# Slot tables by one-hot products on TensorE in place of indirect transfers, and the first expert's weights loaded in the last iterations

## The diff under test

The tables in DRAM, their initial stores, the scatters and the loads are gone. VectorE splits each slot number into its low 7 bits and the rest, and makes a one-hot row of 128 and one of 64 for it, the latter times the token's number plus one. A product of the two on TensorE, summed over the batch's tokens, is a table of 128 x 64 slots, which VectorE adds to a running table; the product of batch b is made in the next iteration, ahead of the ranks, and the last one after the iterations. The selection works on this table directly. The first expert's weights are loaded at the end of iteration 16 and halved (`weights(0, 0)` on ScalarE and VectorE) at the head of iteration 17; the second's are loaded after the gates are stored.

```diff
+        def pe_slots(pe, o):
+
+            for a in range(2):
+                for t in range(TT):
+                    last = pe.matmul(o[:, a * NI:(a + 1) * NI], hot_lo[:, t, a, :], hot_hi[:, t, a, :],
+                                     start=t == 0, stop=t == TT - 1)
+            return last
...
             wait_dense(pe, "ranks", i)
+            o = dense("ranks")
+            if has(b - 1):
+                pe.wait_ge(slots_ready, b)
+                pe_slots(pe, o[:, P:P + 2 * NI])
             pe.wait_ge(masks_ready, b + 1)
...
-            pe.wait_ge(ids_sel, 1)
-            pe.transpose(Dn[0][:, 0:NI], tabf[:, 0, :], ident[0:NI, 0:NI])
-            pe.transpose(Dn[0][:, NI:2 * NI], tabf[:, 1, :], ident[0:NI, 0:NI]).then_inc(idsT_full, 1)
+            pe.wait_ge(slots_ready, B)
+            pe_slots(pe, Dn[0][:, 0:2 * NI]).then_inc(slots_full, 1)
...
             def body(i):
+                if is_late(i - 1):
+                    weights(0, 0)
...
-            act.wait_ge(ids_ready, 1)
-            weights(0, 0)
             xtf(0, 0)
...
                     dve.wait_ge(masks_ready, b + 1)
+                    if has(b - 1):
+                        dve.tensor_tensor(slot_ids[:, :, :], slot_ids[:, :, :],
+                                          dense("ranks")[:, P:P + 2 * NI].rearrange("p (a n) -> p a n", a=2), ALU.add)
...
-                    if not first(b):
-                        dve.wait_ge(scattered, b * 64)
-                    link(dve.tensor_copy(tok_i[:, :], tok_f[:, :]))
-                    link(dve.tensor_scalar(tok_f[:, :], tok_f[:, :], float(S), None, ALU.add))
-                    dve.tensor_copy(slot_u[:, :, :], slot[:, :, :]).then_inc(slots_ready, 1)
+                    link(dve.tensor_copy(slot_u[:, :, :], slot[:, :, :]))
+                    dve.tensor_scalar(slot_lohi[:, 0, :, :], slot_u[:, :, :], P - 1, None, ALU.bitwise_and)
+                    link(dve.tensor_scalar(slot_lohi[:, 1, :, :], slot_u[:, :, :], 7, None, ALU.logical_shift_right))
+                    link(dve.tensor_copy(slot_at[:, :, :, :], slot_lohi[:, :, :, :]))
+                    for t in range(TT):
+                        for a in range(2):
+                            dve.tensor_scalar(hot_lo[:, t, a, :], count_up[:, :], slot_at[:, 0, t, a:a + 1], None, ALU.is_equal)
+                            last = dve.tensor_scalar(hot_hi[:, t, a, :], count_up[:, 0:NI], slot_at[:, 1, t, a:a + 1],
+                                                     tok_f[:, t:t + 1], ALU.is_equal, ALU.mult)
+                    last.then_inc(slots_ready, 1)
...
-            link = Chain(dve, b_link, 27, 0)
-            dve.wait_ge(ld_tab, 16)
-            dve.wait_ge(ld_tab2, 16)
-            dve.wait_ge(pool_b, 3)
+            link = Chain(dve, b_link, 25, 0)
             dve.wait_ge(cnt_full, 1)
             link(dve.tensor_copy(cnt[:, :], Dn[1][:, 0:16]))
...
+            dve.wait_ge(slots_full, 1)
+            link(dve.tensor_tensor(slot_ids[:, :, :], slot_ids[:, :, :],
+                                   Dn[0][:, 0:2 * NI].rearrange("p (a n) -> p a n", a=2), ALU.add))
+            link(dve.tensor_tensor(ids_f[:, :], slot_ids[:, 0, :], slot_ids[:, 1, :], ALU.subtract))
+            link(dve.tensor_tensor(ids_f[:, :], ids_f[:, :], first_own[:, :], ALU.mult))
+            link(dve.tensor_tensor(ids_f[:, :], ids_f[:, :], slot_ids[:, 1, :], ALU.add))
...
-            weights(0, 0)
             xt_split(0, 0)
             gates()
...
-                scatter(i - 3)
                 norm_p(i, 7)
...
+                if is_late(i):
+                    sp.wait_ge(*is_full("v11", B - 1))
+                    load_w(0)
...
-            sp.wait_ge(scattered, B * 64)
             sp.wait_ge(cnt_full, 1)
-            for a in range(2):
-                sp.dma_start(tabs[:, a, :], slot_d[a].rearrange("(n p) a -> n (p a)", p=P))\
-                    .then_inc((ld_tab, ld_tab2)[a], 16)
+            sp.wait_ge(slots_full, 1)
...
-            load_expert(0, 0)
-            load_expert(1, 1)
+            load_b(0, 0)
+            load_b(1, 1)
             sp.wait_ge(gates_ready, 1)
             sp.dma_start(gates_d.rearrange("(p c) a -> p (c a)", p=P), gate[:, :, :].rearrange("p c j -> p (c j)"))\
                 .then_inc(gates_stored, 16)
+            load_w(1)
```

More of the change, by code:

```diff
@@ L65, in xattn_moe @@
     qk_d = [nc.dram_tensor(f"self_{n}_rows", (H, 3, SD, S), F32).ap() for n in "qk"]
-    slot_d = [nc.dram_tensor(f"slot_tokens_{j}", (E * C, 1), I32).ap() for j in range(2)]
     whole = ExitStack()
@@ L89, in xattn_moe @@
         g2c, b2c = keep("g2c", [P, KD]), keep("b2c", [P, KD])
+        NI = E * C // P
+        count_up, slot_pos, spare_id = keep("count_up", [P, P]), keep("slot_pos", [P, NI]), keep("spare_id", [P, NI])
+        slot_ids = keep("slot_ids", [P, 2, NI])
         part_a = ExitStack()
@@ L130, in xattn_moe @@
         my = OY[:, 1, :]
-        spare_ids, no_ids = (OY[:, k, 0:E * C // P].bitcast(I32) for k in range(2))
         by_tile = sa("by_tile", [P, 4, TT])
@@ L143, in xattn_moe @@
         slot, oob = L2[:, :, 0:2], L2[:, :, 2:4]
-        slot_u = sa("slot_u", [P, TT, 2], U32)
-        tok_i = sa("tok_i", [P, TT], I32)
+        slot_u = sa("slot_u", [P, TT, 2], I32)
+        slot_lohi, slot_at = sa("slot_lohi", [P, 2, TT, 2], I32), sa("slot_at", [P, 2, TT, 2])
+        hot_lo, hot_hi = sa("hot_lo", [P, TT, 2, P]), sa("hot_hi", [P, TT, 2, NI])
         part_a.close()
@@ L154, in xattn_moe @@
         w1s, w2s = sc("w1s", [P, KD, F]), sc("w2s", [P, FT, D])
-        W1 = [(sc(f"W1h{k}", [P, KD, F], F32R), sc(f"W1l{k}", [P, KD, F], F32R)) for k in range(2)]
-        W2 = [(sc(f"W2h{k}", [P, FT, D], F32R), sc(f"W2l{k}", [P, FT, D], F32R)) for k in range(2)]
+        W1, W2 = [], []
+        for k in range(2):
+            W1.append((sc(f"W1h{k}", [P, KD, F], F32R), sc(f"W1l{k}", [P, KD, F], F32R)))
+            W2.append((sc(f"W2h{k}", [P, FT, D], F32R), sc(f"W2l{k}", [P, FT, D], F32R)))
         b1e = [sc(f"b1e{k}", [P, FT]) for k in range(2)]
@@ L168, in xattn_moe @@
         Ra = sc("route_all", [P, B, TT, 16])
[L169 to L172, removed]
+        first_own, ids_f, ids_m = (sc(n, [P, NI]) for n in ("first_own", "ids_f", "ids_m"))
         cnt = sc("cnt", [P, 2 * E])
@@ L186, in xattn_moe @@
         pool_consts, pool_rest = sem("pool_consts"), sem("pool_rest")
-        zeroed = [sem("table0_zeroed"), sem("table1_spare")]
-        spare_zeroed, spare_ready = sem("spare_zeroed"), sem("spare_ready")
+        spare_zeroed = sem("spare_zeroed")
         bias_full, bias_ready = sem("bias_full"), sem("bias_ready")
@@ L214, in xattn_moe @@
         slots_ready = sem("slots_ready")
-        scattered = sem("scattered")
         def split(src, w):
@@ L275, in iterations, with is_late @@
                 body(i)
+        def is_late(i):
+            return isinstance(i, int) and i == B
         def has(b):
@@ L609, in pe_ranks @@
             mm = [M[:, t, :, :].rearrange("p a e -> p (a e)") for t in range(TT)]
-            o = dense("ranks")
             pe.matmul(o[:, 0:16], upper[:, :], mm[0], start=True, stop=False)
@@ L628, in pe_biases @@
             last.then_inc(bias_full, 1)
-        cnt_full, idsT_full = sem("cnt_full"), sem("idsT_full")
-        xt_hi, pool_link, pool_b2, ld_tab2 = (sem(n) for n in (
-            "xt_hi", "pool_link", "pool_b2", "ld_tab2"))
+        cnt_full, slots_full = sem("cnt_full"), sem("slots_full")
+        xt_hi, pool_link = sem("xt_hi"), sem("pool_link")
         ld_b1, ld_b2 = [sem(f"ld_b1_{k}") for k in range(2)], [sem(f"ld_b2_{k}") for k in range(2)]
@@ L644, in xattn_moe @@
         y_added = [sem(f"y_added{k}") for k in range(2)]
-        b_link, ids_sel, ids_ready, pool_b = sem("b_link"), sem("ids_sel"), sem("ids_ready"), sem("pool_b")
-        ld_route, ld_tab = sem("ld_route"), sem("ld_tab")
+        b_link, ids_ready = sem("b_link"), sem("ids_ready")
+        ld_route = sem("ld_route")
         exb_in, exb = sem("exb_in"), sem("exb")
@@ L873, in neg_y @@
                 act.wait_ge(negy_full, i - 1)
-                if first(i - 2):
-                    for s in zeroed:
-                        act.wait_ge(s, 16)
                 act.activation(my[0:H, :].bitcast(F32R), Sn[0][0:H, 0:S], ACT.Copy).then_inc(scores_free[0], 1)
@@ L957, in P3aT, with weights @@
                 act.activation(O2T[:, :, :], bank(dense("P3aT")), ACT.Copy).then_inc(dense_free[dbank["P3aT"]], 1)
+            def weights(e, e2):
+                act.wait_ge(ld_w1, e * 16 + 16)
+                if not first(e, 2):
+                    act.wait_ge(m1_full, (e - 1) * 16)
+                act.activation(W1[e2][0][:, :, :], w1s[:, :, :], ACT.Copy).then_inc(we_hi, 1)
+                act.wait_ge(ld_w2, e * 16 + 16)
+                if not first(e, 2):
+                    act.wait_ge(m2_full, (e - 1) * 4)
+                act.activation(W2[e2][0][:, :, :], w2s[:, :, :], ACT.Copy).then_inc(we_hi, 1)
             split_hi([0])
```

(104 more changed lines are left out.)

## What the kernel has to compute

```python
top1 = jnp.argmax(probs, axis=-1)
top2 = jnp.argmax(jnp.where(m1 > 0, -jnp.inf, logits), axis=-1)
loc1 = jnp.cumsum(m1, axis=0) - 1.0
loc2 = jnp.cumsum(m2, axis=0) - 1.0 + m1.sum(0, keepdims=True)
...
buf = jnp.zeros((N_EXPERTS, C, D), x.dtype)
buf = buf.at[top1, s1].set(x, mode='drop')
buf = buf.at[top2, s2].set(x, mode='drop')
h = jax.nn.relu(jnp.einsum('ecd,edf->ecf', buf, w1) + b1[:, None, :])
y = (jnp.einsum('ecf,efd->ecd', h, w2) + b2[:, None, :]) * (1.0 - MOE_TOKEN_DROPOUT)
y1 = y[top1, jnp.minimum(s1, C - 1)]
y2 = y[top2, jnp.minimum(s2, C - 1)]
return g1[:, None] * y1 + g2[:, None] * y2
```

## Where the time went without the edit

| | |
|---|---|
| time, median of 3 runs | 1803.17 us (1802.67 to 1806.99) |
| the profiled execution's own time | 1802.7 us |
| its span | 1800.9 us |
| mean granted TensorE clock | 0.955 of full speed |
| busy share | PE 90%, DVE 56%, POOL 52%, ACT 50% |

### Its profile

The page is one execution under the profiler, slowest core; times in us unless marked ns, Lnnn a source line. Parts: engine busy times, 40 slices in busy tenths (PEclk is TensorE's granted clock), DMA queues, the critical chain, the costliest instruction groups (busy, mean ns, idle before and its releaser), DMA issues.

```text
span 1800.9 us, 36075 instructions
## 1 busy us (share of the span) xinstructions
PE 1627.3 (90%) x11975; PEld 1270.3 (71%) x11975; DVE 1012.3 (56%) x2361; ACT 903.9 (50%) x2390; POOL 944.2 (52%) x1018
## 2 busy tenths in 40 slices
PE   5999999999999999999999999998854699999996
PEld 4766676676767666676766667675532699999996
DVE  3455466666656566566656656565442655555542
ACT  3554545545364554536464454635211566666652
POOL 3554455554545545464554546455112577777773
PEclk8999999999999999999999999999655799999998
DMA  5011212131120213122120312202120544444332
GB/s 160 19 51 38 77 31 72 39 87 58 42 76 30 70 29 94 40 60 76 30 70 29 87 34 68 71 21 72 37 64 19 178 98 98 98 93 91 57 45 24
DMA packets 125215, 114.03 MB, mean 63 GB/s; under 512 B 30272, under 2 KB 120256, under 8 KB 125120
## 3 DMA queue, kind: packets, MB, share of 16 engines
q1 hardware_dynamic: 108736, 95.93, 18.3%
q0 software_dynamic: 16384, 16.86, 5.7%
HBM read 69.89 MB, written 42.60 MB: 62 GB/s over the span
## 4 chain that ended last, share of the span: by engine, by line
PE 64%; DVE 12%; issue 8%; ACT 6%; POOL 5%; DMA 3%; SPq 2%; DVEq 0%; POOLq 0%; ACTq 0%
PE dense L545 7%; PE dense L355 5%; PE dense L347 5%; PE scores L423 5%; PE dense L348 4%; PE dense L349 4%; PE scoresT L464 4%; PE attn_out L501 4%; ACT P_rows L892 3%; PE scores L439 3%; POOL P_rows L1657 3%; DVE neg_max L1197 3%; PE attn_out L348 2%; PE attn_out L349 2%; PE attn_out L347 2%
## 5 line engine op out<-in xcount | busy, mean ns | idle before, releaser
L1657 POOL TENSOR_SCALAR P_rows<-P_rows,rcx 128x256 f32<-128x256 f32 x512 | 465.1, 924 | 358.6 <-DVE rcx L1213 358.6
L892 ACT ACTIVATE P_rows<-scores,neg_max 128x256 f32<-128x256 f32 x512 | 235.6, 478 | 158.3 <-DVE neg_max L1197 158.3
L1197 DVE TENSOR_REDUCE neg_max<-scores 128x2 f32<-128x512 f32 x256 | 164.9, 686 | 68.0 <-PE scores L423 67.1
L916 ACT ACTIVATE PT<-scoresT 128x512 f32<-128x512 f32 x256 | 139.7, 603 | 122.7 <-PE scoresT L481 120.6
L1205 DVE TENSOR_REDUCE self_neg_max<-scores 128x2 f32<-128x512 f32 x256 | 164.1, 683 | 53.0 <-PE scores L439 52.9
L1525 DVE TENSOR_TENSOR Hl<-hid,Hh 128x512 fp32r<-128x512 f32 x128 | 86.1, 693 | 136.2 <-ACT Hh L1073 136.2
L464 PE MATMUL scoresT<-ident,P_rows 128*128 128x128 f32 x1024 | 140.4, 281 | 23.3 <-ACT PT L916 22.3
L423 PE MATMUL scores<-KT,QT 64*128 64x256 f32 x1024 | 147.2, 406 | 13.2 <-ACT self_out_T L877 6.1
L464 PEld LDWEIGHTS scoresT<-ident,P_rows 128*128 128x128 f32 x1024 | 112.5, 142 | 51.2 <-issue 25.0
L501 PE MATMUL attn_out<-PT,Vx 128*64 128x256 f32 x1024 | 140.6, 396 | 0.9 <-DVE PT L1221 0.9
L1725 POOL DMA_INDIRECT out_rows<-ys,idx x64 | 114.5, 1789 | 49.5 <-DVE ys L1541 31.9
(11 more groups left out here) (246 smaller groups left out, 4379.4 us busy)
## 6 DMA issues: line engine op xcount, KB each, us to landing
self_q<-self_q_rows SPq DMA_DIRECT2D x64, 192.0 KB, 3.5
self_k<-self_k_rows SPq DMA_DIRECT2D x64, 192.0 KB, 4.1
self_q_rows<-q_parts_hi SPq DMA_DIRECT2D x64, 128.0 KB
self_k_rows<-k_parts_hi SPq DMA_DIRECT2D x64, 128.0 KB
w1s<-in_L_ffn_w SPq DMA_DIRECT2D x8, 1024.0 KB, 5.3
w2s<-in_L_ffn_w SPq DMA_DIRECT2D x8, 1024.0 KB, 7.6
xt<-in_x SPq DMA_DIRECT2D x16, 256.0 KB, 3.0
ct<-in_ctx SPq DMA_DIRECT2D x16, 256.0 KB, 2.7
```

The costliest lines, as they stand in the source:

```text
L892: last = act.activation(PN[:, r, s, q, :], bank(Sn[s])[:, q, :], ACT.Exp, bias=nm[:, q, h:h + 1], accum_out=den[:, r, 2 * s + q:2 * s + q ...
L916: act.activation(PT[:, 2 + 2 * (u % 2) + s, :], Sp[s][:, :], ACT.Exp, scale=YS).then_inc(scoresT_free[s], 1)
L1197: dve.tensor_reduce(nm[:, :, 2 * t + s], bank(Sn[s]), AX_X, ALU.max, negate=True)\
L1657: last = pool.tensor_scalar(PN[:, t % 2, s, q, :], PN[:, t % 2, s, q, :], rcx[:, t % 2, 2 * s + q:2 * s + q + 1], None, ALU.mult)
```

## On the chip

Change in run time: +0.51%.

The changed kernel takes 1812.51 us (median of 6 runs, 1811.02 to 1818.55) against 1802.92 us of the kernel before in the same comparison: ratio 1.0051, 95% interval 1.0037 to 1.0065. It is slower by half a per cent.

A forecast was written before the change was run, and what follows sets the result against it. The prediction took TensorE to bound the sixteen iterations, with nothing overlapping after the last. Its terms, -16 + 7 + 1.5 + 1 + 0 = -6.5 us, gave 1796.7 us, range 1787 to 1807.

The forecast's parts named there:

- VectorE gets some 1.5 us more per iteration, mostly hidden: +1 us.: VectorE in each iteration: the change adds about 1.5 us of work, mostly hidden behind other work, costing 1 us in total.
- strongest rival: Iterations: longer VectorE chain delays TensorE 1 us in each of 13, gathers stay 14 us: about 1814 us; slower given 0.14.
- Passage between the parts, -16 us: After the last iteration: slots to row numbers 17.2 to about 6 us, gathers 14.2 to about 10; together -16 us.
- Products, +7 us: TensorE, each iteration from the fifth: four f32 products of 64 columns at 0.13 us over 13 full iterations, +7 us.
- Halving ahead of the last batch's iteration, +1.5 us: ScalarE: halving the weights, 1.9 us a tensor, now stands ahead of the last batch's iteration; counted as +1.5 us.
- GpSimd without the scatters, 0.: GpSimd: it loses the scatters, but TensorE hardly waits for it, so the term is 0.

## Review

### Why the prediction was wrong

It forecast 1796.7 us, a gain of 6.5 us; measured was a loss of about 9.6 us. It set 9.5 us of added work against 16 us saved; by the two profiled executions, which lie 8.6 us apart, 14.3 us were saved after the last iteration, but 8.6 us were lost up to iteration 14, 12.8 from there to iteration 18, and 1.5 in the expert groups of the second part. The main cause of the loss is VectorE's one-hot work in the last iterations, where the pipeline drains. There it stands ahead of the copy of the self-attention output that TensorE waits for. With that work alone moved behind VectorE's other work in iterations 14 to 17 the kernel took 0.9989 times the time of before (0.9975 to 1.0003), where the change took 1.0051 times (1.0037 to 1.0065), and the loss from iteration 14 to 18 fell from 12.8 to 2.6 us. TensorE's waits for that copy in these iterations were 4.8 us before, 10.0 in the change and 4.8 again with the work moved.

- **The step that failed: "VectorE gets some 1.5 us more per iteration, mostly hidden: +1 us."** It took the full iterations for all of them. There TensorE also has the next batch's work, and an iteration grew by 0.62 us in all, products included. From iteration 15 on no next batch is left: in that iteration TensorE sat idle for 3.19 us until the copy behind the one-hots came. VectorE's busy time grew by 3.1 us in a full iteration, not 1.5. The operations were also longer than the 0.2 us assumed: in iteration 15, while GpSimd scaled attention rows, the one-hot operations took 0.27 to 0.50 us; in iteration 17, with GpSimd quiet, 0.28 to 0.31. Part of what moving them gained is the clock: over 22.7 us from iteration 15's rank product on TensorE, the granted clock was 0.87 before, 0.85 in the change and 1.00 with the one-hots moved. In the drain alone, moving the work gave back 10.2 us, where the term has 1 us for everything. The prediction named VectorE's longer chain as its strongest rival, but priced it over 13 full iterations, not over the four of the drain. That its 1814 us lies near the measured 1812.5 is chance: it also kept the gathers at 14 us, and they fell to 9.65.
- **Passage between the parts, -16 us: nearly right.** The slots to row numbers took 7.65 us where about 6 was forecast and 17.2 was measured before; the gathers took 9.65 us where about 10 was forecast and 14.2 was measured before. Together 14.1 us were saved.
- **Products, +7 us: too large, with two errors that partly cancel.** A product of f32 leaves two records in the trace, so four products are 1.0 us of TensorE in an iteration, not the 0.52 counted from one record each. But with the products and their additions left out iteration 14 came only 4.3 us sooner, and the drain lost as much as with them. A full iteration became 0.3 us shorter, since TensorE then waits for VectorE's normalised output instead (6.0 us of waits in 425 us without, 1.1 with). The other half of the 0.62 us has no run that shows its cause; TensorE waits 0.7 us an iteration for the copy behind the one-hots there, and had no such wait before.
- **Halving ahead of the last batch's iteration, +1.5 us: right in kind.** Moving it to that iteration's end gave back 1.7 us of the step from iteration 16 to 17, and with the early loading and halving both undone 2.4 came back, but then the gathers took 3.1 us longer. So the early loading is nearly a wash.
- **GpSimd without the scatters, 0.** TensorE's waits from 765 to 1190 us show none for GpSimd, before or after, so nothing there contradicts it; no run put the scatters back by themselves.

The Trainium skill, GPSIMD Engine Reference, section 1 Specifications, states that GpSimd's SBUF interfaces are shared with VectorE, which contends there in its two-port modes or with two SBUF inputs. The trace fits it, with conversions of 0.33 and 0.41 us beside GpSimd's scaling and 0.17 without; which mode they ran in is not shown, and no run took GpSimd's work away by itself.

### What to carry to other kernels

Price added work on a second engine separately for the full iterations and for the drain of a pipeline: what the others' work covers in the first stands on the path in the second. Look at which instruction comes next in that engine's order and who waits for it; moving the same dozen operations to the end of an iteration took 10 us off the drain, part of it by a higher clock, but when done in the full iterations too it made each of these 1.4 us longer. Count a product's cost by the iteration (busy time divided by iterations), not by the record.

### What the runs showed of the hardware

- VectorE's small operations took about twice their time while GpSimd was at work on SBUF: in the change the conversion of 128x8 integers took 0.41 us in iteration 15, beside GpSimd, and 0.17 us in iteration 17 without, the one-hots of 128 columns up to 0.50 and 0.29.
- In full iterations at full clock, products of f32 with 64 columns and with 8 cost TensorE about the same: 11.0 and 11.6 us for 88 records, 0.13 us each.
- The granted clock can fall in the middle of full iterations, in an execution whose code there is as in the change (with the weights' part undone, 0.89 in two windows of 15 us), and the two iterations took 1.6 and 1.7 us longer; a difference of that size between single profiles says nothing.
